# Two pairs of products that share their weights are joined: logits with the shared product, numerators with denominators

## What was changed

The banks c0 and c1 become one tile c01, b0_ and b1_ become b01. attend issues one product of 144 columns for each group of tokens, two groups in a bank; the four groups lie as [bank, group in bank, 144]. logits issues one product of 136 columns (gate1 and shared_w, neighbours in `small`) for each group in the same way; TensorE's function shared and its semaphore are gone, and its readers wait for l_filled. VectorE reads both results with patterns of four dimensions. The multiply of divide becomes two of 256 elements, one for each bank. Context lines of the diff are cut.

```diff
@@ -1079,6 +1079,8 @@
         wo1, gate1, shared_w, shared_b = column("wo1"), column("gate1"), column("shared_w"), column("shared_b")
+        first = sum(SMALL_COLUMNS[n] for n in list(SMALL_COLUMNS)[:list(SMALL_COLUMNS).index("gate1")])
+        gate_shared = small[:, first:first + E + D]
         block_mask = column("block_mask")
@@ -1181,13 +1183,13 @@
         tb = pb("tb", [P, T])
-        c0 = pb("c0", [P, T])
-        c1 = pb("c1", [P, T])
+        c01 = pb("c01", [P, 2, T])
+        c0, c1 = c01[:, 0], c01[:, 1]
         a0 = pb("a0", [P, T])
...
         a2 = pb("a2", [P, T])
-        b0_ = pb("b0_", [P, T])
-        b1_ = pb("b1_", [P, T])
+        b01 = pb("b01", [P, 2, T])
+        b0_, b1_ = b01[:, 0], b01[:, 1]
         ps_h = (a0, a1)
@@ -1222,8 +1224,8 @@
             "combT_ready".split())
-        sh_filled, sh_ready, shg_ready, b2_filled, base_ready = (
-            sem(n) for n in "sh_filled sh_ready shg_ready b2_filled base_ready".split())
+        sh_ready, shg_ready, b2_filled, base_ready = (
+            sem(n) for n in "sh_ready shg_ready b2_filled base_ready".split())
         pick_step, picked_ready, earlier_ready, ranks_filled, count_step, counted_ready, slot_step, slot_ready, row_ready = (
@@ -1286,6 +1288,13 @@
             return slice(P * t, P * (t + 1))
+
+        def of_pair(banks, t, width):
+
+            return banks[:, t // 2, width * (t % 2):width * (t % 2 + 1)]
+
+        def of_pairs(banks, width):
+            return banks[:, :, 0:2 * width].rearrange("p k (t n) -> p k t n", t=2)
 
@@ -1607,7 +1616,7 @@
                     act.wait_ge(hTf_filled, b + 1)
-                    act.wait_ge(sh_filled, b)
+                    act.wait_ge(l_filled, b)
                     nc.scalar.copy(hT_f[:], c0[:]).then_inc(hTf_ready, 1)
@@ -1802,16 +1811,21 @@
                     dve.wait_ge(num_filled, nxt + 1)
-                    nc.vector.tensor_scalar(den[:], b1_[:, 0:NT * H], 1e-6, None, ALU.add).then_inc(den_step, 1)
+                    v = of_pairs(b01, P + H)
+                    nc.vector.tensor_scalar(den[:].rearrange("p (k t h) -> p k t h", k=2, t=2), v[:, :, :, P:P + H],
+                                            1e-6, None, ALU.add).then_inc(den_step, 1)
                     dve.wait_ge(den_step, nxt + 1)
...
                     dve.wait_ge(attT1_filled, nxt)
-                    nc.vector.tensor_tensor(att1[:].rearrange("p t (h e) -> p (t h) e", e=HD),
-                                            b0_[:].rearrange("p (n e) -> p n e", e=HD),
-                                            den_inv[:].unsqueeze(2).to_broadcast([P, NT * H, HD]), ALU.mult
-                                            ).then_inc(att1_ready, 1)
+                    for k in range(2):
+                        last = nc.vector.tensor_tensor(
+                            att1[:, 2 * k:2 * k + 2].rearrange("p t (h e) -> p t h e", e=HD),
+                            v[:, k, :, 0:P].rearrange("p t (h e) -> p t h e", e=HD),
+                            den_inv[:, 2 * H * k:2 * H * (k + 1)].rearrange("p (t h) -> p t h", t=2).unsqueeze(3)
+                            .to_broadcast([P, 2, H, HD]), ALU.mult)
+                    last.then_inc(att1_ready, 1)
 
@@ -1822,11 +1836,13 @@
                     dve.wait_ge(l_filled, b + 1)
-                    v = c1[:, 0:NT * E].rearrange("p (t e) -> p t e", t=NT)
-                    nc.vector.tensor_reduce(lmax[:], v, AX.X, ALU.max).then_inc(l_step, 1)
+                    v = of_pairs(c01, E + D)[:, :, :, 0:E]
+                    most = lmax[:].rearrange("p (k t) -> p k t", k=2)
+                    nc.vector.tensor_reduce(most, v, AX.X, ALU.max).then_inc(l_step, 1)
                     dve.wait_ge(l_step, b + 1)
                     dve.wait_ge(lexp_ready, b)
-                    nc.vector.tensor_tensor(lshift[:], v, lmax[:].unsqueeze(2).to_broadcast([P, NT, E]), ALU.subtract
+                    nc.vector.tensor_tensor(lshift[:].rearrange("p (k t) e -> p k t e", k=2), v,
+                                            most.unsqueeze(3).to_broadcast([P, 2, 2, E]), ALU.subtract
                                             ).then_inc(lshift_ready, 1)
@@ -1904,9 +1920,11 @@
                 def shared():
-                    dve.wait_ge(sh_filled, b + 1)
+                    dve.wait_ge(l_filled, b + 1)
                     dve.wait_ge(base_ready, b)
-                    nc.vector.tensor_tensor(sh[:], tokens(c0[:]), over_tokens(shared_b), ALU.add
+                    nc.vector.tensor_tensor(sh[:].rearrange("p (k t) d -> p k t d", k=2),
+                                            of_pairs(c01, E + D)[:, :, :, E:E + D],
+                                            shared_b.unsqueeze(1).unsqueeze(1).to_broadcast([P, 2, 2, D]), ALU.add
                                             ).then_inc(sh_ready, 1)
@@ -2147,9 +2165,7 @@
                     for t in range(NT):
-                        nc.tensor.matmul(b0_[:, quarter(t)], q_exp[:, quarter(t)], context[:, 0:P],
-                                         start=True, stop=True)
-                        last = nc.tensor.matmul(b1_[:, H * t:H * (t + 1)], q_exp[:, quarter(t)], context[:, P:P + H],
+                        last = nc.tensor.matmul(of_pair(b01, t, P + H), q_exp[:, quarter(t)], context[:],
                                                 start=True, stop=True)
@@ -2174,10 +2190,11 @@
                         pe.wait_ge(table_step, 1)
-                    by_token(c1, lambda t: hT_f[:, quarter(t)], gate1, E, l_filled)
-
-                def shared():
-                    by_token(c0, lambda t: hT_f[:, quarter(t)], shared_w, D, sh_filled)
+
+                    for t in range(NT):
+                        last = nc.tensor.matmul(of_pair(c01, t, E + D), hT_f[:, quarter(t)], gate_shared,
+                                                start=True, stop=True)
+                    last.then_inc(l_filled, 1)
 
@@ -2234,7 +2251,7 @@
                 if it.route:
-                    for q, f in ((5, norm2_T), (7, logits), (8, shared), (16, comb_T), (18, ranks), (20, biases)):
+                    for q, f in ((5, norm2_T), (7, logits), (16, comb_T), (18, ranks), (20, biases)):
                         work[place_in(b, q)].append(f)
```

## The program it belongs to

```python
# linear attention of layer 1; q, k: elu + 1, 16 heads of 8
context = jnp.einsum('bthd,bthe->bhde', k, v)
out = jnp.einsum('bthd,bhde->bthe', q, context)
z = 1.0 / (jnp.einsum('bthd,bhd->bth', q, k.sum(axis=1)) + 1e-06)
x = x + ga * ((out * z[..., None]).reshape(b, t, D) @ Wo + bo)
# experts of layer 1; every token goes to its best two of 8
flat = (layernorm(x) * (1 + cb) + sb).reshape(-1, d)
probs = jax.nn.softmax(flat @ gate_W, axis=-1)
topk_w, topk_idx = jax.lax.top_k(probs, 2)
out = 0.5 * jax.nn.gelu(flat @ shared_W + shared_b, approximate=False)
out = out + (sum over the two experts of weight * (gelu(flat @ W1 + b1) @ W2 + b2))
x = x + gb * (normalized out)
```

## Baseline

| | |
|---|---|
| runs | 1116.97, 1114.78, 1120.07 us; median 1116.97 |
| the profiled execution's own time | 1119.82 us |
| its span, first to last instruction | 1118.1 us |
| granted TensorE clock over the span | 0.919 of full |
| TensorE instructions in the records | 7376 products, 7376 weight loads |
| from this profile's chain: PE share | 31% |

### One profiled run, no edit

One profiled execution on the slowest core, in us unless ns is written; L12 is line 12 of the kernel. 1 busy time (PEld: TensorE's weight loads), 2 busy tenths in 40 slices (PEclk: granted clock), 3 DMA queues, 4 the chain that ended last, 5 costly groups with the idle time before them and its releaser, 6 DMA issues. The chain is left out here.

```text
span 1118.1 us, 23986 instructions
## 1 busy us (share of the span) xinstructions
PE 940.1 (84%) x7376; PEld 611.1 (55%) x7376; DVE 762.4 (68%) x1940; ACT 588.9 (53%) x1257; POOL 460.7 (41%) x632
## 2 busy tenths in 40 slices
PE   5389898989798989995489999999898889986982
PEld 3023333323233323332388888888887789986761
DVE  2578887878688888889288756656656556663552
ACT  1038776767577777774224434534533565754551
POOL 5121313223132323120334555754753445765772
PEclk9569999989899999998599899998999889998996
DMA  4523323323241515250440000100100112223332
GB/s 134 133 101 87 121 78 117 83 98 100 85 107 40 159 44 155 96 168 1 145 175 20 20 23 25 32 23 24 31 19 21 48 33 60 68 65 103 107 92 76
DMA packets 56333, 87.11 MB, mean 78 GB/s; under 512 B 10388, under 2 KB 41186, under 8 KB 55568
## 3 DMA queue, kind: packets, MB, share of 16 engines
q1 hardware_dynamic: 45392, 53.75, 16.9%
q0 software_dynamic: 10816, 31.84, 8.0%
HBM read 45.83 MB, written 40.24 MB: 77 GB/s over the span
## 5 line engine op out<-in xcount | busy, mean ns | idle before, releaser
L680 DVE TENSOR_REDUCE nmax<-ps_s 128x1 f32<-128x512 f32 x512 | 321.5, 681 | 66.2 <-PE ps_s L861 64.4
L574 ACT ACTIVATE p_ring<-ps_t 128x512 f32<-128x512 f32 x512 | 286.7, 598 | 130.4 <-PE ps_t L872 127.8
L861 PE MATMUL ps_s<-k_stack,q_stack 56*128 56x512 bf16 x512 | 183.5, 407 | 35.4 <-DMA q_stack<-q_parts_dram 16.5
L872 PE MATMUL ps_t<-q_stack,k_stack 59*128 59x512 bf16 x512 | 187.0, 394 | 5.7 <-ACT p_ring L574 2.5
L885 PE MATMUL ps_av<-p_ring,v_ext 128*32 128x256 f32 x2048 | 167.5, 400 | 3.5 <-ACT att L584 2.3
L861 PEld LDWEIGHTS ps_s<-k_stack,q_stack 56*128 56x128 bf16 x512 | 39.9, 94 | 166.8 <-DVE nmax L680 91.2
L1399 POOL DMA_INDIRECT back_dram<-weights,target x78 | 88.7, 1138 | 77.7 <-DVE weights L2000 56.2
L1665 ACT ACTIVATE weights<-a,wtile 128x128 f32<-128x128 f32 x312 | 89.2, 373 | 36.7 <-PE a L2264 36.2
L1413 POOL DMA_INDIRECT rows_dram<-hrow,slot x64 | 65.6, 1025 | 79.8 <-DVE y L1763 48.1
L2275 PE MATMUL a<-wtile,weights 128*128 128x128 f32 x624 | 86.8, 284 | 13.4 <-DVE weights L2000 7.7
L1572 ACT ACTIVATE hid<-a 128x512 f32<-128x512 f32 x64 | 38.2, 597 | 112.5 <-PE a L2085 112.1
(11 more groups left out here) (279 smaller groups left out, 1543.0 us busy)
## 6 DMA issues: line engine op xcount, KB each, us to landing
rows_dram<-wmod POOLq DMA_DIRECT2D x8, 2340.0 KB, 8.4
k_stack<-k_parts_dram SPq DMA_DIRECT2D x32, 192.0 KB
q_stack<-q_parts_dram SPq DMA_DIRECT2D x32, 192.0 KB
xt<-rows_dram SPq DMA_DIRECT2D x78, 65.0 KB, 1.8
wall<-in_wall SPq DMA_DIRECT2D x1, 4112.0 KB, 12.3
q_parts_dram<-q_parts SPq DMA_DIRECT2D x32, 128.0 KB, 2.4
weights<-back_dram SPq DMA_DIRECT2D x8, 512.0 KB, 4.4
k_parts_dram<-k_parts SPq DMA_DIRECT2D x24, 128.0 KB, 2.3
```

What stands on the lines that cost most here:

```text
L574: nc.scalar.activation(probs[:, u % RING, :], ps_t[u % TBANKS][:], ACT.Exp, scale=HD ** -0.5).then_inc(exp_done, 1)
L680: nc.vector.tensor_reduce(nmax[:, js, n:n + 1], ps_s[u % SBANKS][:], AX.X, ALU.max, negate=True).then_inc(max_done, 1)
L861: nc.tensor.matmul(ps_s[u % SBANKS][:], q_stack[par][row:row + STACK, c, quarter(t)], k_stack[par][row:row + STACK, c, :], start=True, sto ...
L872: nc.tensor.matmul(ps_t[u % TBANKS][:], k_stack[par][rows_, c, quarter(t)], q_stack[par][rows_, c, :], start=True, stop=True).then_inc(t_f ...
```

## Timing with the edit

The edit saved 1.1% of the run time.

The changed kernel takes 1106.5 us (median of 4, 1103.7 to 1112.0) against 1117.4 us (1114.8 to 1120.1) of the kernel before on the same chip. The ratio is 0.9887 with a 95% interval from 0.9851 to 0.9923: 12.6 us faster by the ratio, 10.9 by the medians, where 7.3 were forecast. Two later measurements of the same kernel, with more runs, gave 0.9893 and 0.9904, which is 12.0 and 10.7 us. At the end nearer to no change the three intervals stop at 8.6, 7.3 and 7.5 us off, so the forecast saving lies at or just outside their edge.

What follows compares the result with a forecast made beforehand. TensorE, busy 84% of the span, was taken as the bound wherever others wait for it. Attend 4.0, logits 1.6 and the last two stages 1.7 make 7.3 us off the median 1117.0: 1109.7 us, range 1103.5 to 1116.5.

Steps and rivals of the forecast that it cites:

- Attend: Stages -1 to 5: joined products and split multiply let att_T start 0.57 us earlier in each, 4.0 us in all.
- The record spacing: TensorE in attend: a record of 144 columns takes 0.125 us, eight of them 1.00 us, giving back 0.78 us a stage.
- The divide: VectorE between attend and att_T: splitting its multiply in two adds 0.05 to 0.13 us, taken as 0.10.
- Logits: Logits and shared joined save TensorE 0.84 us a stage; in stages 0 to 5 only 1.6 of 5.0 us arrives at norm1_T.
- The new waits: TensorE before norm1_T: some 0.7 us of new waiting for xh_b in stages 2 and 4, none in stage 3.
- The cap by xh_b: At norm1_T: TensorE moves up only to norm_b's end, by 0.41, 0.08 and 0.84 us in stages 1, 2 and 3.
- Rival A: Logits' saving not capped: all 0.84 us arrives in six stages, tail gives 2.5; 11.5 us off, 1105.5; chance 0.10.
- The last two stages: Stages 6 and 7, beside the expert tiles, and what follows: between 0 and 2.5 us off, taken as 1.7.
- norm1_T to the values: From norm1_T's transposes through the router's steps to the values on TensorE: 9 us of fixed length, unchanged.
- B: Only part arrives: divide costs 0.3 us more than before, tail gives nothing; 4.2 us off, 1112.8; chance 0.19.
- D: Joined records take as long as the two they replace; nothing saved, divide costs 0.7 us: 1117.7; chance 0.04.
- Rival C: Added idle before norm1_T prolongs TensorE's lower clock, 3 us lost in each of six stages: 10.7 us slower, 1127.7; chance 0.07.

Runs made afterwards that it cites:

- one_multiply: Changed kernel with attend's four results 256 columns apart, so den and the multiply are one instruction each: 0.9881 of the kernel before, median 1108.1 us.
- rs_first: Changed kernel with GpSimd's spread_1 (rs_b) at place 2 instead of 4, ahead of the send at place 3: 0.9938 of the kernel before, median 1112.9 us.
- bias_late_again: Changed kernel with one multiply and GpSimd's bias_1 at place 14 instead of 10, measured again on another chip: 0.9863 of the kernel before, median 1104.0 us.

## Looking back

### Why the prediction was right, and where it was not

The direction, and the time within the range, were right; the forecast of 1109.7 lies 3.2 us above the median and within 0.7 us of the two later ones. The time is right; part of that is luck, because a surplus that the sum does not contain (values to attend, -4.0 us) and 3.8 us more before the first attend nearly cancel in the profiled executions. And the two later medians lie so near to the forecast because the kernel before stood at 1118.2 and 1118.1 beside them, not at 1117.0. Point by point:

- **Attend, 0.57 us a stage forecast: 0.65.** The record spacing holds: eight records of 144 columns in 1.15 us with the last one's tail, and den starts 0.71 us nearer to attend, forecast 0.67. The divide became 0.06 us longer, forecast 0.10; one_multiply gave the same 0.06 by undoing it. 4.5 us instead of 4.0. In stage 6, where the full 0.78 were forecast, attend to att_T is 5.10 us instead of 5.79: 0.69.
- **Logits, 1.6 us of 5.0 forecast: 1.6.** Stage by stage the distance from att_T to norm1_T shrank by 0.03, 0.41, 0.08, 0.83, 0.07 and 0.14 us, against 0.02, 0.41, 0.08, 0.84, 0.08 and 0.14 forecast. The new waits are there in stages 2 and 4 and missing in stage 3, as said. The cap by xh_b was read rightly from norm_b's end, and rs_first showed that GpSimd's chain sets it in stages 2, 4 and 5. Rival A's saving without a cap is refuted: TensorE waits 0.37 to 0.75 us for xh_b in five stages.
- **The last two stages, 1.7 us: 2.4 in the mean, with 0.1 to 4.7 between profiles.** One execution can't tell this term: it varies by more than its size.
- **norm1_T to the values, unchanged: 0.4 us shorter over six stages.** It was taken as a fixed length. It isn't: the router's steps take longer where GpSimd's additions overlap them, and which steps those are depends on when each arrives. rs_first stretched it by 1 us, the late bias_1 shortened it by 0.7.
- **The sum's own bounds.** The prediction gives 4.6 to 9.6 us off; its three terms at their ends (3.3 to 4.3, 0.6 to 3, 0 to 2.5) add up to 3.9 to 9.8. The stated range is wider than either.
- **Rivals B and D:** the split cost 0.06 us, and the joined products cost 0.92 us for eight records of 136 columns, not 1.78. Neither came.
- **Rival C, the clock as a loss:** the step that failed. The mechanism was the right one to look at, with the sign taken for granted. "The change adds idle time right before it" was priced as time at the lower level, and never as time given back. The waits of up to 0.75 us ahead of norm1_T cost no clock that shows: no stage from 0 to 4 is longer from the values to attend than before (stage 5 is in one profile of three, 12.5 us instead of 9.3, where it is 9.3 in the other two), and stages 2 and 4, with 0.70 each, are among those that ran at the full clock.

The term that the sum lacks is therefore values to attend, -4.0 us in the mean of three profiles (-0.6, -4.8, -6.4), next to 0.5 for attend, 0.4 before the values and 0.7 in the tail. Shown is that this time goes with the granted clock at the same number of products, and that the kernel before repeats its pattern with two stretches of 12.9 us and none of 9.7. That the change brings the full clock is not shown: the changed kernel has three patterns in three profiles, so part of what differs between kernels can be chance. That both savings together are needed for it is only argued, from three profiles against one each of the parts. Nor does a full-clock stage always leave a gain: one_multiply had one in stage 2 but two of 12.9 us and one of 10.9, so that its sum was 69.1 as before, and its ratio was still the changed kernel's. What decides which stage gets the full clock stays open; no run varied TensorE's work before the values by itself. The profiled executions as a whole are 9.1 us of span apart, 1.8 more than the forecast; the ratios say 10.7 to 12.6 with 3 to 5 us to each side. So a surplus over the forecast is likely, and its size and its place are not settled.

### What to carry to other kernels

Where an f32 product loads its own weights, count records, not columns: two products with the same stationary operand and neighbouring moving columns are worth joining, 0.8 us for each four pairs here. Read how much arrives from the gap between the other chain's end and TensorE's start in each stage, since a saving ahead of a join is worth only that gap. And look at what VectorE's and GpSimd's instructions overlap with before moving either: a move that wins 0.8 us can make a short VectorE step last 1.7, and the opposite move can stretch another to 3.6.

### What the runs showed of the hardware

- A VectorE tensor_scalar of 32 elements that takes 0.29 us took 1.70 when it began 0.03 us after a run of four GpSimd tensor_tensor instructions had begun, and 2.08 when it began 0.35 us before one (rs_first, stages 2 and 1); both ended with the last of the four. One of 512 elements that takes 0.51 us took 3.61 beside a run of six that began 0.04 us after it (bias_late_again). tensor_tensor of 256 elements beside the same additions took 0.6 instead of 0.42, and GpSimd's four then took 1.91 instead of 1.69.
- How much of a stage runs at the lower clock repeated in all six stages between two profiles of the kernel before, and again between two of one multiply with the late bias_1, but not between three of the changed kernel. Each step of it is worth 1.6 us (9.7, 11.3 and 12.9 us for the same 84 to 86 products and loads), as much as the whole logits part of this change.
- One VectorE instruction reads across two banks of PSUM with a step of 256 columns in 0.69 us, the time it takes over one bank.
